# Attention with two queues for the maxima's rows: ScalarE issues one of the three transfers, SyncE the other two

**Trace summary.** How to read it: one execution, slowest core, us unless ns; L and a number is a source line. 1 busy time by engine, 2 the same in 40 slices (tenths; PEclk the granted TensorE clock), 3 DMA queues, 4 the chain that set the end, 5 groups by cost and what they waited for, 6 DMA issues and landing times. The chain is left out here.

```text
span 1830.0 us, 49355 instructions
## 1 busy us (share of the span) xinstructions
PE 1446.4 (79%) x17813; PEld 973.8 (53%) x17813; DVE 1172.3 (64%) x2846; ACT 855.2 (47%) x1881; POOL 423.0 (23%) x582
## 2 busy tenths in 40 slices
PE   3899999999999973788888888888888836404763
PEld 2677777777777772444444444444444424204543
DVE  4877877887878643566666666666666548893332
ACT  4666666556666530455555555555555523201110
POOL 1311221211221202222222222222222100005775
PEclk9999999999999995999999999999999955557786
DMA  4000000000000001222222222222222151105673
GB/s 144 2 3 3 3 2 3 3 3 3 3 3 2 3 3 55 74 77 76 76 76 76 76 76 76 76 76 76 76 76 76 43 188 55 41 0 133 149 162 55
DMA packets 81455, 100.34 MB, mean 55 GB/s; under 512 B 14619, under 2 KB 74784, under 8 KB 76576
## 3 DMA queue, kind: packets, MB, share of 16 engines
q1 hardware_dynamic: 73632, 88.36, 16.1%
q0 software_dynamic: 7680, 9.98, 3.2%
HBM read 71.25 MB, written 26.61 MB: 53 GB/s over the span
## 5 line engine op out<-in xcount | busy, mean ns | idle before, releaser
L1266 ACT ACTIVATE b_PT<-b_bS 128x384 f32<-128x384 f32 x512 | 246.4, 489 | 315.6 <-PE b_bS L1170 307.9
L1368 DVE TENSOR_REDUCE b_nm<-b_bM 128x2 f32<-128x384 f32 x512 | 260.4, 548 | 31.5 <-PE b_bM L1147 22.4
L1142 PE MATMUL b_bM<-b_band,b_identb 128*128 128x384 bf16 x512 | 174.3, 340 | 66.4 <-DVE b_nm L1368 41.9
L1165 PE MATMUL b_bS<-b_band,b_identb 128*128 128x384 bf16 x512 | 170.0, 332 | 22.3 <-DMA b_QS<-b_MT 18.6
L1147 PE MATMUL b_bM<-b_KS,b_QS 72*128 72x192 bf16 x1024 | 171.6, 249 | 0.0
L1170 PE MATMUL b_bS<-b_QS,b_KS 128*128 128x192 bf16 x1024 | 168.1, 246 | 0.0
L644 DVE SCALAR_TENSOR_TENSOR a_y<-a_zp,a_cw,a_y 128x256 f32<-128x256 f32 x336 | 143.0, 484 | 33.3 <-ACT a_zp L445 32.1
L1377 DVE LOAD_MASK_SELECT b_den<-b_bO x64 | 0.9, 14 | 226.4 <-PE b_bO L1183 226.4
L1183 PE MATMUL b_bO<-b_PT,b_VA 128*32 128x192 f32 x2048 | 136.4, 338 | 4.2 <-ACT b_PT L1266 0.5
L1142 PEld LDWEIGHTS b_bM<-b_band,b_identb 128*128 128x128 bf16 x512 | 49.4, 97 | 160.0 <-DVE b_nm L1368 110.6
L313 PE MATMUL a_L<-a_Ti,a_AL 64*64 64x64 f32 x3072 | 110.0, 223 | 28.1 <-DVE a_o L747 19.6
(11 more groups left out here) (208 smaller groups left out, 3066.3 us busy)
## 6 DMA issues: line engine op xcount, KB each, us to landing
b_KS<-b_scratch SPq DMA_DIRECT2D x96, 192.0 KB
b_QS<-b_scratch SPq DMA_DIRECT2D x96, 192.0 KB
b_scratch<-b_parts SPq DMA_DIRECT2D x64, 192.0 KB, 2.3
e_wgu<-in_w_gu SPq DMA_DIRECT2D x48, 192.0 KB, 3.1
e_rows<-e_hw SPq DMA_DIRECT2D x32, 152.0 KB, 1.8
e_wdn<-in_w_dn SPq DMA_DIRECT2D x48, 96.0 KB, 3.6
b_ctx<-in_ctx SPq DMA_DIRECT2D x32, 128.0 KB, 2.0
out_dram<-x_residual SPq DMA_DIRECT2D x2, 2048.0 KB
```

Of the source, the lines that this page charges most:

```text
L1142: nc.tensor.matmul(o[:, 0:2 * SPAN].rearrange("p (h k) -> p h k", h=2), identb[:, :], band[:, qt:qt + 1, :].to_broadcast([P, 2, SPAN]), st ...
L1165: nc.tensor.matmul(o[:, 0:2 * SPAN].rearrange("p (h k) -> p h k", h=2), identb[:, :], band[:, kt:kt + 1, :].to_broadcast([P, 2, SPAN]), st ...
L1266: nc.scalar.activation(PT[n % 4][:, :, :].rearrange("p h t -> p (h t)"), bS[n % 2][:, 0:2 * SPAN], ACT.Exp).then_inc(exp_s, 1)
L1368: nc.vector.tensor_reduce(nm[:, qt, 2 * hp:2 * hp + 2], bM[n % 2][:, 0:2 * SPAN].rearrange("p (h k) -> p h k", h=2), AX.X, ALU.max, negate ...
```

**Timings so far.**

- time, median of 3 (range): 1831.22 us (1831.13 to 1832.14)
- profiled execution: 1831.81 us, span 1830.0 us
- granted TensorE clock, mean: 0.906
- PE busy: 1446.4 us (79%)
- DVE busy: 1172.3 us (64%)
- ACT busy: 855.2 us (47%)
- POOL busy: 423.0 us (23%)

**Computes.**

```python
scores = jnp.einsum('bqhd,bkhd->bhqk', q, k) / jnp.sqrt(d)
band = jnp.abs(idx[:, None] - idx[None, :]) <= 64
scores = jnp.where(band[None, None], scores, neg)
attn = jax.nn.softmax(scores, axis=-1)
o = jnp.einsum('bhqk,bkhd->bqhd', attn, v).reshape(n, t, e)
o = o @ w_out.T + b_out
y = jax.nn.relu(jnp.transpose(o, (0, 2, 1))) * encodings
out = jnp.einsum('nit,io->not', y, w_ct) + b_ct[None, :, None]
```

**Change tried.** SyncE issues two of the three transfers, those of the second and third part. ScalarE issues the transfer of the first part, right behind its copy into b_MT, once its own copy is signalled as complete; it gets the batch and the buffer of the next unit as arguments. The consumers wait for the same count as before.

```diff
             def max_rows(u, b, p):
                 sp.wait_ge(mt_s, u + 1)
-                for a in range(3):
+                for a in range(1, 3):
                     sp.dma_start(QS[p][ROWS + a:ROWS + a + 1, b * NH:(b + 1) * NH, :],
                                  MT[a * NH:(a + 1) * NH, :]).then_inc(mrow[b], 16)
...
-            def turned(u):
+            def turned(u, b, p):
                 act.wait_ge(mt_mm, u + 1)
                 nc.scalar.copy(MT[:, :], m2h[0:3 * NH, 0:KEYS]).then_inc(mt_s, 1)
+                act.wait_ge(mt_s, u + 1)
+                nc.scalar.dma_start(QS[p][ROWS:ROWS + 1, b * NH:(b + 1) * NH, :], MT[0:NH, :]).then_inc(mrow[b], 16)
...
                         act.wait_ge(mrow[b], 16 * 3 * (i + 1))
-                        turned(u + 1)
+                        turned(u + 1, 1 - b, p if b == 0 else 1 - p)
...
-            turned(0)
+            turned(0, 0, 0)
```

**Effect.** Slower: a run takes 0.88% more time than it did.

The kernel with the change takes 1848.80 us (median of 4, 1843.89 to 1849.76) against 1831.18 us (median of 4, 1831.04 to 1832.14): 17.6 us slower by the medians. The ratio of after to before is put at 1.0088, about 16 us, with a 95% interval of 1.0071 to 1.0104, which is 13 to 19 us. The profiled execution of after took 1843.89 us (span 1842.1); it is the fastest of the four.

The account below looks back on a forecast made before the run. The prediction took VectorE's reduction, not the rows, to bound the slot's turn, and ScalarE's issue to delay it: no gain from earlier rows, 1831.2 + 6 = 1837 us, range 1826 to 1842 us.

Parts of the forecast that it names:

- The wait for the rows would go: TensorE's first score of the next slot waits 0.61 us for the last row; landing 0.68 us sooner ends this.
- Its removal would bring nothing: Behind that score, the third block of maxima waits 0.24 us more for VectorE's reduction; an earlier score gains nothing.
- The slots of a tile's first batch would take the delay up: In slots with b = 0, 0.88 us of idle time before the eighth exponential takes up the delay.
- The size of the delay: ScalarE's issue, 0.68 us, makes the last weighing late; 31 slots lose 0.2 to 0.25 us, 6 to 8 in all.

**Why the prediction was right in its direction and too small.**

**The main cause.** ScalarE's issue of the transfer takes 0.64 us, and the next exponential starts only 0.19 us behind its end. Standing between the copy of the maxima and the seventh exponential, it holds that exponential back to 1.22 us from the start of the copy, where it was 0.51. In the slots of a tile's second batch 0.31 us of this is absorbed: before, the last weighing stood that long behind a projection on TensorE, when its exponentials were done. The remaining 0.40 us goes through the weighing, VectorE's reading of the weighted values and its first reduction to TensorE's maxima, and lengthens the step, from the copy of the maxima in such a slot to the next copy, from 11.62 to 12.02 us. Over the 31 such slots that lead into another one it is 31 x 0.40 = 12.4 us of the measured 17.6. That the hold is the cause, and not the transfer or the second queue, was shown from both sides, beside runs of the kernel before at 1831.5 us. With the issue moved behind the eighth exponential, the same transfers took 1831.1 us. With the transfers left on SyncE and ScalarE held by a plain copy in that place, the last weighing came 0.26 us later and the kernel took 1840.7 us.

**The wait for the rows would go: right.** SyncE's part fell from 2.04 to 1.34 us, and the 18.0 us that TensorE waited for the rows fell to nothing in the trace.

**Its removal would bring nothing: right.** With one of the three transfers left out and no issue on ScalarE the kernel took 1832.1 us, no faster than before; TensorE's wait for the reductions grew from 41.9 to 64.5 us instead. The 18 us looked like a reserve, and VectorE ended last all along.

**The slots of a tile's first batch would take the delay up: right.** There the eighth exponential waits for its score, for 0.88 us before and 0.17 us after, and the step stayed at 11.27 us.

**The size of the delay: wrong, and this was the failed step.** The prediction was 1837 us, in a range of 1826 to 1842. It took 0.68 us for ScalarE's issue, from SyncE's own, and let the seventh exponential start right at the issue's end, at 1.07 us from the copy. That put the last weighing 0.2 to 0.25 us late, and over 31 slots it used the low end, 6 us. The issue itself was no longer than that (0.64 us), but the 0.19 us between its end and the first result behind it belong to the hold, and the prediction had them at nothing. The exponential started at 1.22, 0.15 us later than reckoned (0.19 less the 0.04 by which the issue was shorter), and since the slack was used up by then, all of it went into the step: 0.40 instead of 0.25 us. On a path where part of a delay is absorbed, a small error in the delay is a large one in what is left. With 0.40 us the sum is 1831.2 + 12.4 = 1843.6 us, already outside the range given.

**A term that was missing: the clock.** In the change TensorE waits for the reductions in one piece of about 1.0 us, after 0.32 us at the weighing. Behind this wait the granted clock fell in three slots of the profiled execution. It reads 0.50, the 1.2 GHz level, for about 3 us, and each of these steps takes 13.0 to 13.1 us, 1.0 more. Why only three fell stays open: in another such slot, with the same waits, TensorE was as busy over the same 3 us (1.81 us against 1.80), and the clock stayed at 1.00, the 2.4 GHz level. With five extra matmuls in the idle place the dips were not in the trace. With one transfer left out and ScalarE not held, TensorE had a wait of up to 1.0 us too, and two dips; with the issue behind the eighth exponential that wait was at most 0.9 us, and there was none. So in these traces the dips stand only behind the long single wait, in a few of its slots; that the wait brings them about is argued from one trace of each kernel, not shown. The Trainium skill tells in "TensorE: Matmul & The Clock Gate", section "A second HAM failure mode: psum-queue depth-cycling", of another kernel in which frequent short idle times between groups of matmuls make the clock go back and forth. The trace agrees in this, with idle times of at most about 1 us around these dips; before, with 0.61 and 0.24 us and a score between them, no step of these slots is longer than 11.62 us.

**What stays open.** In the profiled executions the attention, from the first copy of maxima to the last, grew by 15.0 us (12 us by the delay, 3.0 by the dips), which lies within the interval of 13 to 19 us for the whole kernel; the medians differ by 17.6. The profiled execution of the change was the fastest of its four, and it differs from the profiled one of before by only 12.1 us, since the part outside the attention's copies was 2.9 us shorter. That part moves by itself, from 1102.6 to 1106.0 us among the traces of before, the change and four trial kernels. How many dips the other three executions had can't be seen. With the filled idle place the times still spread over 7.3 us, and those of the kernel before over 6.6 us beside it, without such dips in its trace, so a spread of that size needs no dips.

**The time that SyncE saved.** The Trainium skill says in "DMA: Bandwidth & Descriptors", section "Issuing engines are not separate DMA queues", that issuing from several engines saves only the sequencer's time to start a transfer. The trace agrees: SyncE saved 0.70 us, and the first score waited no more. About the same time, 0.64 us, is then spent on ScalarE, where instructions of the path stood behind it.

**What to carry to other kernels.**

An issue is an instruction in the order of its engine: before it is put on a computing engine, ask what stands behind it there, and put it behind the last instruction that others wait for; here that made the issue free (1831.1 us against 1831.5), though it gained nothing. A wait that ends last at one instruction may have another one right behind it, with an end of its own; take the wait away for a trial (here by leaving out one transfer) before paying for its removal. When a delay is partly absorbed, reckon it from result to result, with the gaps at both ends of the new instruction.

**What the runs showed of the hardware.**

With the change, SyncE and ScalarE started their issues in the same moment (1016.36 us) and hardly hindered each other: 0.64 us for one on ScalarE, 1.34 us for two on SyncE, whose three took 2.04 alone. ScalarE can run exponentials while it issues, if they stand ahead of the issue: with the issue moved, it started at 1011.76 us while the seventh exponential ran from 1011.50 to 1011.99, and the eighth ran from 1011.89. What stands behind the issue waits for all of it, here 0.64 us and 0.19 us more.
